# One semaphore per gather, and at most four gathers ahead of their landing

### What is the reference?

```python
cont_emb = emb_table[:CONT_FIELD][None, :, :] * conts[:, :, None]
cate_emb = emb_table[cates]
cc = jnp.concatenate([cont_emb, cate_emb], axis=1)
gram = jnp.einsum('bfd,bgd->bfg', cc, cc)
pairs = gram[:, ROWS, COLS]
X = jnp.concatenate([cont_emb.reshape(cc.shape[0], -1), cate_emb.reshape(cc.shape[0], -1), pairs], axis=1)
X = jax.nn.relu(_layernorm(X @ W1 + b1, ln1_g, ln1_b))
X = jax.nn.relu(_layernorm(X @ W2 + b2, ln2_g, ln2_b))
logit = jax.nn.sigmoid(X @ Wout + bout)
```

### What was edited?

Each of the 26 gathers of a tile gets its own semaphore. From tile 1 on, GpSimd waits ahead of gather f for the landing of gather f - 4 of the same tile (for the first four, for gathers 22 to 25 of the tile before), and puts an instruction of its own (`stands_alone`, a semaphore increment) behind each such wait. TensorE waits ahead of each transposition for the two gathers that fill its block, where it waited once a group.

```diff
+GATHERS_OUT = 4
...
-        gathered = [sem(f"gathered{g}") for g in range(NG)]
+        gathered = [sem(f"gathered{f}") for f in range(CATE)]
...
                     for f in range(2 * a, 2 * b):
+                        if not first:
+                            if f >= GATHERS_OUT:
+                                pool.wait_ge(gathered[f - GATHERS_OUT], 16 * x + 16)
+                            else:
+                                pool.wait_ge(gathered[f - GATHERS_OUT + CATE], 16 * x)
+                            stands_alone(pool)
                         nc.gpsimd.indirect_dma_start(
                             out=xb[:, f * DIM:(f + 1) * DIM], out_offset=None, in_=emb,
                             in_offset=bass.IndirectOffsetOnAxis(
                                 ap=idx[:, par, field_at(f):field_at(f) + 1], axis=0),
-                        ).then_inc(gathered[g], 16)
+                        ).then_inc(gathered[f], 16)
...
             def transpose_group(x, g, first=False):

                 a, b = GROUPS[g]
-                n = 16 * 2 * (b - a)
-                pe.wait_ge(gathered[g], n * x + n)
                 if g >= 2:
                     pe.wait_ge(ts_lo, NG * x + g - 1)
                 elif not first:
                     all_taken(x - 1)
                 for kt in range(a, b):
+                    for f in (2 * kt, 2 * kt + 1):
+                        pe.wait_ge(gathered[f], 16 * x + 16)
                     last = nc.tensor.transpose(t_bank(g)[:, (kt - a) * P:(kt - a + 1) * P],
                                                xb[:, kt * P:(kt + 1) * P], ident[:, :])
```

### Where does the old version spend its time?

How to read it: one execution, slowest core, us unless ns; L and a number is a source line. 1 busy time by engine, 2 the same in 40 slices (tenths; PEclk the granted TensorE clock), 3 DMA queues, 4 the chain that set the end, 5 groups by cost and what they waited for, 6 DMA issues and landing times.

```text
span 834.1 us, 11403 instructions
## 1 busy us (share of the span) xinstructions
PE 776.4 (93%) x3775; PEld 638.0 (76%) x3775; DVE 480.2 (58%) x954; ACT 500.3 (60%) x831; POOL 510.1 (61%) x456
## 2 busy tenths in 40 slices
PE   6567789999999999999999999999999999999994
PEld 1346567878888788887888878888777888888883
DVE  2446365546565465654656556565466666655666
ACT  0555665765857658576585765857667554545441
POOL 5776177777777777777777777777300243344433
PEclk9777997999999999999999999999999999999997
DMA  9999237566474664737647365474764210111000
GB/s 270 163 162 59 59 44 49 51 27 48 27 50 49 26 48 26 50 48 27 47 27 49 49 26 47 27 49 49 92 202 152 76 51 26 50 50 50 25 1 0
DMA packets 28285, 50.64 MB, mean 61 GB/s; under 512 B 12477, under 2 KB 12733, under 8 KB 28263
## 3 DMA queue, kind: packets, MB, share of 16 engines
q0 software_dynamic: 15536, 15.33, 37.7%
q1 hardware_dynamic: 9991, 26.32, 10.2%
q10 hardware_dynamic: 2736, 8.71, 2.6%
HBM read 41.93 MB, written 8.40 MB: 60 GB/s over the span
## 4 chain that ended last, share of the span: by engine, by line
PE 89%; DVE 4%; ACT 3%; issue 2%; DMA 1%; POOL 1%; ACTq 0%; DVEq 0%
PE acc L496 25%; PE acc L498 24%; PE acc L497 24%; PE tr L538 4%; PE tr L575 3%; PE gr L575 3%; PE tr L521 2%; PE gr L521 1%; DMA xb<-in_L_rec_emb_table,idx 1%; ACT g_move L745 1%; PE tr L673 1%; DVE w_lo L1001 1%; PE gr L673 1%; POOL xb L459 1%; ACT g_still L742 1%
## 5 line engine op out<-in xcount | busy, mean ns | idle before, releaser
L459 POOL DMA_INDIRECT xb<-in_L_rec_emb_table,idx x416 | 432.2, 1039 | 133.6 <-issue 128.4
L496 PE MATMUL acc<-w_hi,x_hl 128*128 128x512 f32 x416 | 176.5, 424 | 26.9 <-DVE w_lo L1001 19.3
L498 PE MATMUL acc<-w_hi,x_hl 128*128 128x512 f32 x416 | 167.4, 402 | 0.0
L497 PE MATMUL acc<-w_lo,x_hl 128*128 128x512 f32 x416 | 167.2, 402 | 0.0
L479 POOL TENSOR_TENSOR raw_lo<-raw_lo,raw_hi 128x1024 f32<-128x1024 f32 x15 | 35.9, 2390 | 156.2 <-ACT raw_lo L896 156.2
L745 ACT CAST g_move<-x_hl 64x384 fp32r<-64x384 f32 (+1 forms) x192 | 125.6, 654 | 2.2
L496 PEld LDWEIGHTS acc<-w_hi,x_hl 128*128 128x128 f32 x416 | 81.4, 196 | 48.6 <-DVE w_lo L1001 20.6
L496 PE MATMUL acc<-w_hi 128*128 128x512 f32 x256 | 101.0, 395 | 1.4 <-DVE raw_lo L1187 1.4
L742 ACT CAST g_still<-x_hl 64x384 fp32r<-64x384 f32 (+1 forms) x96 | 99.4, 1036 | 2.1
L498 PE MATMUL acc<-w_hi,w_lo 128*128 128x512 f32 x256 | 99.7, 390 | 0.0
L497 PE MATMUL acc<-w_lo,w_hi 128*128 128x512 f32 x256 | 99.7, 389 | 0.0
(11 more groups left out here) (111 smaller groups left out, 1177.5 us busy)
## 6 DMA issues: line engine op xcount, KB each, us to landing
h_scratch<-h_row ACTq DMA_DIRECT2D x16, 512.0 KB, 4.0
raw_hi<-h_scratch SPq DMA_DIRECT2D x16, 512.0 KB, 3.7
raw_lo<-in_L_rec_W SPq DMA_DIRECT2D x26, 256.0 KB, 13.9
xb<-in_L_rec_emb_table,idx POOLq DMA_INDIRECT x416, 5.3
raw_lo<-in_L_rec_W SPq DMA_DIRECT2D x8, 512.0 KB, 4.2
raw_hi<-in_L_rec_W SPq DMA_DIRECT2D x6, 512.0 KB, 6.9
raw_lo<-in_L_rec_W SPq DMA_DIRECT2D x10, 104.0 KB
raw_hi<-in_L_rec_b SPq DMA_DIRECT2D x1, 512.0 KB, 3.9
```

What stands on the lines that cost most here:

```text
L459: nc.gpsimd.indirect_dma_start(out=xb[:, f * DIM:(f + 1) * DIM], out_offset=None, in_=emb, in_offset=bass.IndirectOffsetOnAxis(ap=idx[:, p ...
L496: nc.tensor.matmul(o, a, w, start=first, stop=False)
L497: nc.tensor.matmul(o, a, v, start=False, stop=False)
L498: return nc.tensor.matmul(o, b, w, start=False, stop=last)
```

### How fast was the old version?

| what | before |
| --- | --- |
| median of 3 runs | 835.9 us |
| the profiled execution: its own time | 835.95 us |
| the profiled execution: span | 834.1 us |
| TensorE (PE) busy | 776.4 us, 93% |
| GpSimd (POOL) busy | 510.1 us, 61% |
| VectorE (DVE) / ScalarE (ACT) busy | 480.2 us / 500.3 us |
| mean granted TensorE clock | 0.968 of full speed |

### Faster or slower?

The edit cost 2.4% of the run time.

The kernel after the change takes 855.73 us (median of 10 runs, 851.77 to 860.62), the kernel before it 836.17 us in the same comparison (832.07 to 839.1). The ratio is 1.0238 (95% interval 1.0214 to 1.0263): slower by 19.6 us. The profiled execution took 855.85 us, its span is 854.0 us against 834.1 us.

A forecast was written before the change was run, and what follows sets the result against it. TensorE was taken to bound the kernel from about 130 us, with gathers narrowly hidden. 835.9 + 11 (steady part) + 2 (TensorE's waits) + 9 (start) = 858 us, range 840 to 884 us.

The forecast's parts named there:

- 11 us for the steady part: Gathers from tile 2 to tile 15: 0.05 us more on each of 363 steps, 18 us, less the slack of 7.
- 2 us for TensorE's waits: TensorE's transpositions: 22 extra waits a tile may add 2 us.
- 9 us for the start: Tile 1: its last gather goes out 12 to 15 us later, delaying the W1 rows TensorE waits for; 9 us counted.
- 7 us of slack: End of tile 15's gathers: the last lands near 598 us, its group is transposed at 605.01 us, some 7 us between.
- A gated gather would take 1.39 us: Steady part: landing 5.1 us plus 0.3 us to the next start, over four, 1.35 us; with scatter 1.39, against 1.339.
- The rival that was named: Fewer gathers land faster, the gate never holds in the steady part, W1 loads finish sooner: 832 us; faster had chance 0.06.

### Why was the prediction right, and which of its steps were wrong?

The main cause: with four gathers in flight GpSimd has to stand still whenever a gather lands late, and GpSimd has no spare time to catch up. Before the change it needed 34.8 us for the 26 gathers of a tile, back to back, and TensorE needed 34.8 us for a tile as well. With the change GpSimd's waits for landings add up to 23.4 us from tile 2 on, the pace goes from 1.339 to 1.393 us a gather, and TensorE waits for gathers for 9.6 us. With the gate taken out, and all else of the change kept, the kernel took 1.0087 times the kernel before; with eight gathers in flight in place of four 1.0042 times; with the change as it is 1.0238 times. So the gate of four costs 1.5 to 2.0%, or 13 to 16 of the 19.6 us. The upper end is the likelier: all executions without the gate had a mean granted TensorE clock of 0.967 to 0.969, and against the kernel before at such a clock (median 835.6 us) they are only 3.7 us longer, at 839.3 us. That rest is mostly the price of TensorE's extra waits, 3.3 us in the trace.

The prediction was slower, 858 us within 840 to 884; measured were 855.73 us. The direction and the size were right, but that the sum came within 3 us is in part luck. It was 11 us for the steady part, 2 us for TensorE's waits and 9 us for the start. The traces, 19.9 us apart, give 11.9 us for GpSimd's stalls up to the last gather, 3.4 us for TensorE's waits, 1.6 us for the start and 3.0 us behind the last gather, which was not in the sum. So a start that was put 7 us too high made up for terms that were too low or missing. Its steps:

**GpSimd runs back to back with 7 us of slack, and more than that becomes TensorE's.** Right. In the change TensorE still ran free in tiles 3 and 4 and waited for a gather first in tile 5; the last gather began 24.6 us later than before, and TensorE's last transposition of gathered rows 16.9 us later (621.9 against 605.0 us). The difference, 7.7 us, is the slack.

**A gated gather would take 1.39 us, from (5.1 + 0.3) / 4 and some scatter.** The value came out, 1.393 us, by a way that was partly wrong. The prediction kept the landing at 5.1 us and had the gate bite a little at nearly every gather. In fact the median landing fell to 3.7 us and most gathers went out with the usual gap of 0.30 us; most of the loss, 16.4 of 23.4 us, came in bursts 5.4 to 9.3 us behind the issue of the 512 KB store of a tile's first-layer result, 1.2 us a store, when landings rise to 4.9 to 5.7 us. With that store cut to 32 KB the stalls shrank from 23.4 to 10.3 us and TensorE no longer waited for any gather. The burst was there before the change (landings of 6.0 to 6.4 us behind the store, no gap): an ungated GpSimd goes on issuing and the queue drains later, while a gated one hands each late landing on as lost time. The Trainium skill says in "DMA: Bandwidth & Descriptors", section "Issuing engines are not separate DMA queues", that DMAs started by the scalar, sync or gpsimd engine all run on the same 16 DMA engines and interleave; the trace agrees, since ScalarE's store stretches GpSimd's gathers from 2.4 to 3.6 us ahead of it to 4.9 to 5.7 us behind it.

**The start would cost 9 us.** This step failed. TensorE reached the first group of tile 2 only 1.6 us late. Two things were missed. The gathers of tile 1 did go out late, the last at 90.63 us in place of 79.13 us, 11.5 us where 12 to 15 us were foreseen, but the last of the W1 rows behind them followed at 110.38 us, only 5.0 us later than before: GpSimd stood idle for 14.6 us ahead of the four where it had stood 21.2 us. And TensorE came to that point sooner, the last group of tile 1 being transposed at 98.1 us in place of 104.3 us, so that it could wait longer for the W1 rows. Its waits for split rows of W1 over the whole span, before and after:

```profile
PE acc L496 <- DVE w_lo L1001: 20.5, 6, 10.4
```

```profile
PE acc L503 <- DVE w_lo L1008: 28.2, 8, 10.3
```

That TensorE came sooner goes with four in flight in tile 1, in one trace each: with the store cut and four in flight from tile 1 on the group was at 98.2 us; with the limit of four from tile 2 on at 104.7 us, with eight in flight at 104.8 us, without the gate at 101.7 us. The profile shows a higher granted clock there, between 40 and 80 us 0.84 and 0.82 of full speed in the two kernels with four in flight in tile 1, 0.76 before, with tile 1 ungated and with eight, and a DMA share of 0.71 and 0.68 in place of 0.95 to 0.97. Which of the two let TensorE run sooner was not separated. With tile 1 ungated the kernel took 1.0201 times the kernel before, or 1.0171 times at a like granted clock, so the gated start is worth 0.4 to 0.7%; the intervals of 1.0201 and 1.0238 overlap, so it may be less. That is some 3 to 6 us, more than 1.6 us on TensorE's side and less than the 9 us of the prediction. A likely reason, argued and not shown, is that GpSimd's start, 5.0 us later, also uses up slack that the steady part then lacks.

**TensorE's extra waits would cost 2 us.** Right in kind, too small. The cost lies at one place, the first group of a tile. The timeline of TensorE in two tiles of the kernel before and of the kernel after, neither of which waited for a gather:

```profile
167.28 0.63 PE L521 MATMUL tr<-ident,xb 128*128 128x128 f32 x4
...
202.09 0.63 PE L521 MATMUL tr<-ident,xb 128*128 128x128 f32 x4
```

```profile
169.17 0.69 PE L528 MATMUL tr<-ident,xb 128*128 128x128 f32 x4
...
204.24 0.68 PE L528 MATMUL tr<-ident,xb 128*128 128x128 f32 x4 [0.32 <-ACT dots L788]
```

The distance is 34.81 us before and 35.07 us after: 0.26 us a tile, 3.4 us in 13 tiles. The kernel without the gate shows the same. At the other three groups 0.47 to 0.49 us pass from the matmul ahead to the matmul behind, as before, wherever no gather was waited for.

**What was not in the sum: 3.0 us behind the last gather.** Waiting for it, TensorE was busy for only 1.21 of 5 us. The windows of the kernel after, TensorE alone (window and its length, busy time, granted clock, DMA share, GB/s):

```profile
617.00:622.00 5.00, 1.21 (x7) 1.00 0.56 123
622.00:627.00 5.00, 5.00 (x16) 0.66 0.31 86
627.00:632.00 5.00, 5.00 (x29) 1.00 0.80 266
...
642.00:647.00 5.00, 4.61 (x18) 0.66 0.01 2
647.00:652.00 5.00, 5.00 (x23) 1.00 0.31 93
```

After the idle stretch the granted clock is at its lower level, 1.2 GHz, for part of two windows; before the change both places show 1.00. The matmuls there follow each other at 0.43 us instead of 0.23 us, and the two places cost about 1.4 and 1.6 us. The second dip is not the gate's: the kernel without the gate has it too (0.85 and 0.81 between 621 and 631 us), and so has the one with eight in flight (0.83 there); the one with the small store has not. What brings it is open.

**The rival that was named**, that fewer gathers in flight land faster and so the gate never holds, was half true: they do land faster, 3.7 against 5.1 us, but not behind the store. The W1 loads did leave TensorE ahead in tile 1, and then it waited for the W1 rows instead.

### What carries over to other kernels?

A limit on DMAs in flight is to be set by the longest landing that occurs, not by the median: here the steps were 1.25 us and landings in the steady part reached 7.1 us with four in flight and 8.3 us with eight, so four steps were too few and eight, 10 us, cost GpSimd nothing. Look for the bulk transfer that shares the DMA engines, since its burst is what a tight limit turns into idle time. And ask first whether the issuing engine has spare time in which to make up a stall: one that issues back to back has none, though its busy share was only 61% here, and each pause goes through to the engine behind it once the slack is used.

### What did the runs show of the hardware?

- Busy share hid GpSimd's saturation. An indirect DMA of 128 rows of 256 bytes takes it 0.94 us and a gap of 0.30 us that the profile calls "issue", so 1.25 us each; with some that last 1.5 us and more the mean step is 1.339 us. The wait and semaphore increment ahead of a gather fit in that gap: with eight in flight it stays at 0.30 us.
- The row of a gather in GpSimd's timeline does not show when its data land. The Trainium skill says in "Perfetto Trace Analysis", section "DMA Instruction — SWDGE (GPSIMD)", that the reported end is the end of descriptor generation and not of the data movement. The traces agree: the instruction is over after 0.94 us, the data lands 2.3 to 13.7 us after its start.
- Waits that are met still cost TensorE where short matmuls follow each other: 0.26 us a tile at the first group, nothing that shows at the three others.
- With four in flight gathers landed sooner: median 3.7 us, against 4.0 us and 5.1 us in the two kernels without a limit. With eight it was 4.1 us, no less than in one of those (all between 300 and 400 us). What sets 4.0 and 5.1 us apart is open.
- One kernel's executions differ with the mean granted TensorE clock: the kernel before took 831.3 to 833.3 us at 0.972 to 0.977 and 835.3 to 836.0 us at 0.967 and 0.968.
